# Four transformer blocks on one core: a new order of work in the thin attentions

## The chip, the core and the metric

The kernel runs on one core of a Trainium2 chip. A core has five engines with instruction streams of their own: TensorE (PE) multiplies matrices into PSUM, VectorE (DVE) and ScalarE (ACT) work element by element on SBUF and PSUM, GpSimd (POOL) works on SBUF, and SyncE (SP) issues transfers. Each runs its own instructions in order, and semaphores alone tie them together. The metric is the device time of one execution in microseconds.

## The reference

Four models are applied one after the other to x, 16 sequences of 128 tokens with 128 features, with a context of 120 tokens of 96 features for each sequence. Every model is made of layer norms, self-attention, cross-attention to the context and feed-forward layers, with residual sums. L0 and L2 are one block of self-attention, cross-attention and a gated feed-forward; L3 is four layers with a plain feed-forward; L1 is self-attention, feed-forward, cross-attention, feed-forward. All attentions have 16 heads. In L0, L2 and L3 a head is 64 wide, in L1 only 8, as its weights are 128 x 128:

```python
q = (x @ wq).reshape(B, T, num_heads, hd)
k = (ctx @ wk).reshape(B, S, num_heads, hd)
v = (ctx @ wv).reshape(B, S, num_heads, hd)
scores = jnp.einsum('bthd,bshd->bhts', q, k) / np.sqrt(hd).astype(x.dtype)
p = jax.nn.softmax(scores, axis=-1)
o = jnp.einsum('bhts,bshd->bthd', p, v).reshape(B, T, E)
return o @ wo + bo
```

## The kernel before, in words

The network is 22 stages in a row. The tokens stay in SBUF, and each stage walks over eight groups of two sequences. Each engine has its own program for each kind of stage, written out by hand: the order of the lines is the order of execution, and a pair of groups is the body of a loop.

The two attentions of L1 are called thin. A head of 8 columns is laid out in a space of 32 (`space`): 16 heads take 512 columns, of which 384 hold zeros from the zero-filled `w_raw`. The queries and keys of a group come in four chunks of 128 rows, v in one piece of 512 columns for each sequence. The weights are held as a high and a low part, and a product is made in three passes (`three_passes`, L1192 to L1195) into one PSUM bank.

Scores go by quads of four heads: eight quads a group, in four score banks, `score_ps[q % 4]`. A group Q begins with quads 0 to 3 already scored, and its quads 8 to 11 are quads 0 to 3 of the next group. For each quad DVE takes the row maximum (`row_max`, L843), ACT makes four exponentials with their sums (`exponentials`, L589), DVE the reciprocals (`inverse_sum`, L848), POOL multiplies (`normalise`, L471); PE transposes two quads at once (`transpose_probs`, L1237), ACT copies both (`evacuate_pT`, L599), PE multiplies with v (`weigh_values`, L1247), DVE copies the result (`evacuate_out`, L866) and PE projects it (`project_out`, L1261).

Between these steps of group g stand the q/k chunks and v of group g + 1: chunks 0 to 2 are copied by DVE (L853), chunk 3 by ACT (`evacuate_qk`, L576); v of the first sequence is copied by DVE (L859), of the second by ACT (`evacuate_v`, L581). The four chunks go to the banks of `thin_qk_bank` (L241); chunk 3 uses `score_ps[0]`, which is free when the exponentials of quad 4 are done, while chunk 0 uses a bank that is free when DVE has copied the output of pair 0. The eight PSUM banks are four score banks and the four halves of `pT_both`, which transposes, outputs, chunks, v, layer norm rows and projections share. `thin_group` of ACT is at L646, of DVE at L1010, of PE at L1439.

POOL's program of an attention is one function for thin and wide ones (`group`, L507). In the first six groups it also splits one sixth of the weights of the next attention into high and low part (`split_part`, L485, with L496 and L498). Behind each second group it makes the inverse deviations for the next stage (L449, L452), which wait for the statistics that DVE makes from the updated tokens (L734 to L747).

## Time and profile before

| what | value |
|---|---|
| timed runs | 2769.93, 2776.67, 2777.16 us |
| median | 2776.67 us |
| profiled execution | 2768.92 us |
| span of its instructions | 2767.1 us |
| granted clock of TensorE, mean | 0.993 |
| thin self-attention, loop | 433.95 to 571.65 us |
| thin cross-attention, loop | 625.54 to 768.50 us |

The span is the time from the first to the last instruction of the profiled execution; 1.8 us of its own time lie outside it. A timeline row has start, duration, engine, line, operation, tiles (out<-in), shape and count, and in brackets how long the engine had stood idle before it and what ended the wait. A grouped row has busy time and mean duration behind the first bar, idle time and what ended it behind the second. Numbers in the names of tiles are left out. PEclk is the granted clock of TensorE as a share of 2.4 GHz.

### The profile page before, as it was taken

The numbers are of one execution on the slowest core, as the hardware profiler recorded it, in microseconds if no ns is written. First come the engines' busy times: TensorE is split into PE (matmuls) and PEld (weight loads), VectorE is DVE, ScalarE is ACT, GpSimd is POOL, SyncE is SP. The second block draws the span as 40 slices with busy tenths as digits, with TensorE's granted clock in tenths as the row PEclk, the third lists the DMA queues.
The fourth block names the chain that finished last, engine by engine and source line by source line (L and its number), as shares of the span: only waits on it lengthen the run. The fifth ranks groups of instructions, "written<-read, shape, count | busy, mean of one in ns | idle before, by whom it ended". The sixth has DMA issues, their size and how long they took to land.

```text
span 2767.1 us, 94199 instructions
## 1 busy us (share of the span) xinstructions
PE 2678.1 (97%) x33408; PEld 2485.8 (90%) x33408; DVE 2177.6 (79%) x5284; ACT 2147.1 (78%) x8476; POOL 1347.1 (49%) x1484
## 2 busy tenths in 40 slices
PE   7999998888899999999999999999999999999999
PEld 7999997777789999999999999999999999999998
DVE  7787777777778787777878878887888777878876
ACT  5888777867868888768888778888688888688886
POOL 4545466544545444464444445454355444454443
PEclk9999999998999999999999999999999999999999
DMA  4000000001000000000000000000000000000000
GB/s 117 0 4 2 0 2 13 0 2 38 20 20 1 23 10 0 21 16 1 23 9 19 9 9 11 21 1 19 17 1 23 10 0 20 17 0 1 2 0 17
DMA packets 39784, 36.19 MB, mean 13 GB/s; under 512 B 13088, under 2 KB 33824, under 8 KB 39424
## 3 DMA queue, kind: packets, MB, share of 16 engines
q1 hardware_dynamic: 39552, 33.14, 4.6%
q8 instruction: 140, 2.29, 0.4%
q14 instruction: 92, 0.75, 0.1%
HBM read 32.09 MB, written 1.05 MB: 12 GB/s over the span
## 4 chain that ended last, share of the span: by engine, by line
PE 87%; issue 5%; POOL 4%; DVE 3%; ACT 1%; DMA 0%; POOLq 0%; DVEq 0%; SPq 0%; ACTq 0%
PE pT_both L1247 13%; PE score_ps L1222 13%; PE pT_both L1193 10%; PE pT_both L1195 8%; PE pT_both L1194 8%; PE pT_both L1237 8%; PE pT_both L1261 7%; PE score_ps L1261 6%; PE pT_both L1557 4%; PE score_ps L1193 3%; PE score_ps L1194 3%; PE score_ps L1195 3%; POOL probs L471 2%; PE pT_both L1189 1%; ACT probs L589 1%
## 5 line engine op out<-in xcount | busy, mean ns | idle before, releaser
L471 POOL TENSOR_TENSOR probs<-probs,rinv 128x480 f32<-128x480 f32 (+1 forms) x896 | 897.8, 1018 | 1067.4 <-DVE rinv L848 1058.2
L589 ACT ACTIVATE probs<-score_ps,negmax 128x128 f32<-128x128 f32 (+1 forms) x3584 | 1248.1, 398 | 80.5 <-DVE negmax L843 74.4
L589 ACT ACTIVATION_READ_ACCUMULATOR probs<-score_ps,negmax 128x1 f32 x3584 | 864.9, 241 | 0.0
L843 DVE TENSOR_REDUCE negmax<-score_ps 128x4 f32<-128x480 f32 (+1 forms) x896 | 544.2, 666 | 194.2 <-PE score_ps L1222 191.4
L599 ACT ACTIVATE pT<-pT_both 128x1024 f32<-128x1024 f32 (+1 forms) x448 | 439.9, 1023 | 220.8 <-PE pT_both L1237 211.3
L1222 PE MATMUL score_ps<-qkT 64*128 64x120 f32 (+3 forms) x7168 | 459.0, 279 | 1.7 <-ACT qkT L576 1.6
L1247 PE MATMUL pT_both<-pT,v_sb 120*64 120x128 f32 (+3 forms) x7168 | 422.5, 278 | 22.5 <-ACT pT L599 22.4
L1222 PEld LDWEIGHTS score_ps<-qkT 64*128 64x128 f32 (+1 forms) x7168 | 423.0, 190 | 11.9 <-issue 6.6
L1247 PEld LDWEIGHTS pT_both<-pT,v_sb 120*64 120x64 f32 (+3 forms) x7168 | 356.4, 133 | 55.2 <-ACT pT L599 27.1
L853 DVE TENSOR_SCALAR qkT<-pT_both 128x512 f32<-128x512 f32 (+1 forms) x526 | 352.5, 675 | 15.9 <-PE pT_both L1195 13.1
L1193 PE MATMUL pT_both<-h_lo,w_hi 128*128 128x256 f32 x963 | 287.0, 298 | 15.0 <-DVE outT L866 12.5
L866 DVE COPY outT<-pT_both 128x512 f32<-128x512 f32 (+1 forms) x448 | 273.0, 643 | 31.7 <-PE pT_both L1247 30.0
L1237 PE MATMUL pT_both<-ident,probs 64*120 64x64 f32 (+1 forms) x7168 | 276.9, 225 | 21.6 <-POOL probs L471 21.4
L1237 PEld LDWEIGHTS pT_both<-ident,probs 64*120 64x120 f32 (+1 forms) x7168 | 240.8, 137 | 60.5 <-issue 36.1
L1195 PE MATMUL pT_both<-h_hi,w_hi 128*128 128x256 f32 x963 | 273.2, 284 | 0.0
L1194 PE MATMUL pT_both<-h_hi,w_lo 128*128 128x256 f32 x963 | 272.6, 283 | 0.0
L1261 PEld LDWEIGHTS pT_both<-wo_sb,outT 128*128 128x128 f32 x1888 | 228.6, 193 | 9.4
L1261 PE MATMUL pT_both<-wo_sb,outT 128*128 128x128 f32 x1888 | 233.3, 277 | 0.0
L1193 PEld LDWEIGHTS pT_both<-h_lo,w_hi 128*128 128x128 f32 x963 | 184.9, 192 | 36.6 <-issue 20.2
L775 DVE TENSOR_SCALAR xhat<-xs,mv,rstd 128x128 f32 (+1 forms) x352 | 210.0, 636 | 7.9 <-issue 6.2
L1194 PEld LDWEIGHTS pT_both<-h_hi,w_lo 128*128 128x128 f32 x963 | 185.3, 192 | 0.0
L1195 PEld LDWEIGHTS pT_both<-h_hi,w_hi 128*128 128x128 f32 x963 | 184.6, 192 | 0.0
(83 smaller groups left out, 4808.2 us busy)
## 6 DMA issues: line engine op xcount, KB each, us to landing
w_raw<-L_xattn_w_qkv SPq DMA_DIRECT2D x12, 512.0 KB, 4.8
w_raw<-L_xattn_w_kv SPq DMA_DIRECT2D x8, 384.0 KB, 5.9
wo_sb<-L_xattn_w_sa_o SPq DMA_DIRECT2D x8, 256.0 KB
w_raw<-L_xattn_w_q SPq DMA_DIRECT2D x4, 512.0 KB, 4.2
wo_sb<-L_xattn_w_ca_o SPq DMA_DIRECT2D x8, 256.0 KB
obias<-out_biases SPq DMA_DIRECT2D x1, 1408.0 KB, 12.8
w_raw<-L_xattn_Wq SPq DMA_DIRECT2D x2, 512.0 KB, 5.0
wo_sb<-L_xattn_Wo SPq DMA_DIRECT2D x4, 256.0 KB
```

Source lines behind the costliest of these rows:

```text
L471: nc.gpsimd.tensor_tensor(p, p, r, ALU.mult).then_inc(probs_ready, 1)
L589: e = nc.scalar.activation(probs[:, q % 4, h, 0:keys], score_ps[q % 4][:, h, 0:keys], ACT.Exp, bias=negmax[:, q % 4, h:h + 1], accum_out=s ...
L599: nc.scalar.activation(dst, both[0:keys, :, :].rearrange("p half (n s) -> p half n s", s=64), ACT.Copy).then_inc(pT_ready, 2)
L843: nc.vector.tensor_reduce(negmax[:, q % 4, :], score_ps[q % 4][:, :, 0:keys], AX.X, ALU.max, negate=True).then_inc(negmax_ready, 1)
L853: nc.vector.tensor_scalar(qkT[:, c, 0:GN + GB * a.keys], bank[:, 0:GN + GB * a.keys], a.root_scale, None, ALU.mult).then_inc(dve_qk_ready, ...
L1193: nc.tensor.matmul(dst, l_hi, r_lo, start=True, stop=False)
L1194: nc.tensor.matmul(dst, l_lo, r_hi, start=False, stop=False)
L1195: return nc.tensor.matmul(dst, l_hi, r_hi, start=False, stop=True)
L1222: m = nc.tensor.matmul(score_ps[(2 * r + odd) % 4][:, h, 0:a.keys], qkT[lo:lo + a.space, c, i * S:(i + 1) * S], qkT[lo:lo + a.space, c, GN ...
L1237: m = nc.tensor.transpose(halves(both[:, half, :])[0:keys, odd, h, :], probs[rows, q % 4 + odd, h, 0:keys], ident[rows, rows])
L1247: m = nc.tensor.matmul(av_ps[q // 2 % 2][lo:lo + a.space, a.out_cols(h)], v_sb[0:a.keys, q // 4, c * 128 + lo:c * 128 + lo + a.space], pT[ ...
L1261: m = nc.tensor.matmul(bank[:, 0:D], outT[:, slot, c, :], wo_sb[:, a.slot, c, :], start=(c == 0), stop=(c == a.chunks - 1))
```

## The change

Five edits, all for the thin attentions only.

- PE makes chunk 3, the one that ACT copies, ahead of chunks 0 to 2, as soon as the exponentials of quad 4 are done; the outputs of pair 1 come between. ACT copies it between the exponentials of quads 5 and 6 instead of 6 and 7.
- PE's transposes of quads 2 and 3 stand ahead of the value matmuls of pair 0.
- DVE makes the reciprocals of quads 4 and 5 and the output copy of pair 1 earlier.
- POOL's weight split stands at the end of a group instead of at its start.
- v is made without its zero columns: the three passes read the 16 x 8 columns that are not zero, the bank holds 128 columns, and the copies spread them to the 32-wide spaces of `v_sb`. What stands between them in `v_sb` is left from earlier stages and meets zero rows of `wo_sb`. ACT copies v behind quad 10 instead of ahead of it.

The two new functions that the copies of v use, and the split on POOL:

```diff
+        def made_v(a, bank):
+            if a.thin:
+                return bank[0:a.keys, 0:HEADS * THIN].rearrange("p (h e) -> p h e", e=THIN)
+            return bank[0:a.keys, :]
...
+        def kept_v(a, v):
+            if a.thin:
+                return v_sb[0:a.keys, v // 2, 0:HEADS * a.space].rearrange("p (h e) -> p h e", e=a.space)[:, :, 0:THIN]
+            return v_sb[0:a.keys, v // 2, (v % 2) * 512:(v % 2) * 512 + 512]
...
-                    if part is not None and following is not None:
+                    if part is not None and following is not None and not a.thin:
                         split_part(following, part, par)
...
+                    if part is not None and a.thin:
+                        split_part(following, part, par)
```

The order on ACT:

```diff
                     exponentials(Q + 5, 5, a.keys)
+                    evacuate_qk(a, g + 1, 3, thin_qk_bank(3))
                     exponentials(Q + 6, 6, a.keys)
-                    evacuate_qk(a, g + 1, 3, thin_qk_bank(3))
                     exponentials(Q + 7, 7, a.keys)
...
+                    exponentials(Q + 10, 10, a.keys)
                     evacuate_v(a, a.number * 32 + (g + 1) * 4 + 2, 2, free_ps[1])
-                    exponentials(Q + 10, 10, a.keys)
                     exponentials(Q + 11, 11, a.keys)
```

The passes of v on PE, in `project_v`:

```diff
+                if a.thin:
+                    def narrow(w):
+                        return w[0:a.rows, a.slot, 2, 0:HEADS * a.space]\
+                            .rearrange("p (h e) -> p h e", e=a.space)[:, :, 0:THIN]
+                    three_passes(bank[0:a.keys, 0:HEADS * THIN].rearrange("p (h e) -> p h e", e=THIN),
+                                 s_hi[:, par, rows], s_lo[:, par, rows], narrow(w_hi), narrow(w_lo))\
+                        .then_inc(v_in_psum, a.counts)
+                    return
```

On PE, the start of a thin group before (`pT_both0` and `pT_both1` are the two pairs of banks, `score_ps0` the first score bank; the rows with ISA and REGISTER_ALU are waits and counters):

```order
L1243 ISA
L1247 MATMUL pT_both0<-pT,v_sb 32x128 x8
L1454 ISA
L1237 MATMUL pT_both1<-ident,probs 128x64 x16
L1456 REGISTER_ALU
L1457 REGISTER_ALU
L1193 MATMUL pT_both0<-h_lo,w_hi 128x256
L1194 MATMUL pT_both0<-h_hi,w_lo 128x256
L1195 MATMUL pT_both0<-h_hi,w_hi 128x256
```

The same place in the changed kernel, whose line numbers are 12 to 22 higher on PE:

```order
L1475 ISA
L1259 MATMUL pT_both1<-ident,probs 128x64 x16
L1265 ISA
L1269 MATMUL pT_both0<-pT,v_sb 32x128 x8
L1478 REGISTER_ALU
L1479 REGISTER_ALU
L1205 MATMUL score_ps0<-h_lo,w_hi 128x256
L1206 MATMUL score_ps0<-h_hi,w_lo 128x256
L1207 MATMUL score_ps0<-h_hi,w_hi 128x256
```

The transposes have passed the value matmuls, and the first chunk behind them is the one in `score_ps0`, chunk 3, where chunk 0 in `pT_both0` stood.

On DVE, the start of a thin group before:

```order
L866 COPY outT<-pT_both 128x256
L842 ISA
L843 TENSOR_REDUCE negmax<-score_ps 128x4 x2
L847 REGISTER_ALU
L848 RECIPROCAL rinv<-sums 128x4
L852 ISA
L853 TENSOR_SCALAR qkT<-pT_both 128x512
L864 REGISTER_ALU
L866 COPY outT<-pT_both 128x256
```

And in the changed kernel:

```order
L878 COPY outT<-pT_both 128x256
L860 ISA
L861 RECIPROCAL rinv<-sums 128x4
L855 REGISTER_ALU
L856 TENSOR_REDUCE negmax<-score_ps 128x4 x2
L876 REGISTER_ALU
L878 COPY outT<-pT_both 128x256
L860 REGISTER_ALU
L861 RECIPROCAL rinv<-sums 128x4
L865 ISA
L866 TENSOR_SCALAR qkT<-pT_both 128x512
```

The reciprocal of quad 4 has passed two row maxima, and the output copy of pair 1 and the reciprocal of quad 5 have passed the copies of chunks 0 and 1.

## Rows read from the trace of the kernel before

**Rows 1.** The page, section 1: busy time of the engines.

```profile
PE 2678.1 (97%) x33408; PEld 2485.8 (90%) x33408; DVE 2177.6 (79%) x5284; ACT 2147.1 (78%) x8476; POOL 1347.1 (49%) x1484
```

**Rows 2.** Stretches: us; PE, PEld, DVE, ACT, POOL busy (instructions); PEclk, DMA, GB/s.

```profile
452.98:472.42 19.44, 16.22 (x242) 13.71 (x241) 15.34 (x38) 16.27 (x73) 10.81 (x12) 1.00 0.01 3
472.42:492.57 20.15, 16.10 (x244) 13.58 (x243) 15.23 (x38) 16.36 (x72) 11.96 (x14) 1.00 0.00 0
...
511.83:533.11 21.28, 17.52 (x243) 14.67 (x242) 15.35 (x38) 16.49 (x73) 11.98 (x14) 0.92 0.00 0
533.11:552.34 19.23, 16.31 (x243) 13.79 (x242) 14.96 (x38) 16.27 (x73) 10.79 (x12) 1.00 0.00 0
552.34:571.65 19.31, 16.21 (x243) 13.69 (x242) 15.54 (x40) 16.34 (x73) 10.16 (x12) 1.00 0.01 2
...
646.80:665.72 18.92, 16.09 (x242) 13.59 (x242) 15.06 (x40) 16.08 (x72) 10.40 (x12) 1.00 0.01 1
665.72:688.97 23.25, 19.67 (x234) 15.89 (x233) 15.23 (x40) 16.43 (x73) 11.89 (x14) 0.73 0.00 0
688.97:710.77 21.80, 19.23 (x250) 16.62 (x251) 15.28 (x40) 16.03 (x70) 10.36 (x11) 0.90 0.00 0
710.77:730.59 19.82, 15.78 (x242) 13.28 (x242) 15.35 (x40) 16.15 (x73) 11.83 (x14) 1.00 0.00 0
...
749.51:768.50 18.99, 16.04 (x243) 13.52 (x242) 15.11 (x40) 16.07 (x73) 9.74 (x12) 1.00 0.01 2
```

**Rows 3.** Grouped lines of ACT in six intervals of the self-attention, 452.98 to 571.65.

```profile
L589 ACT ACTIVATE probs<-score_ps,negmax 128x128 f32<-128x128 f32 x193 | 68.5, 388 | 2.7 <-DVE negmax L843 2.7
...
L599 ACT ACTIVATE pT<-pT_both 128x1024 f32<-128x1024 f32 x25 | 26.1, 1042 | 6.2 <-PE pT_both L1237 6.2
L576 ACT ACTIVATE qkT<-score_ps 128x512 f32<-128x512 f32 x6 | 3.6, 597 | 5.9 <-PE score_ps L1195 5.9
L581 ACT ACTIVATE v_sb<-pT_both 128x512 f32<-128x512 f32 x6 | 3.6, 597 | 5.9 <-PE pT_both L1195 5.9
```

**Rows 4.** Timeline of POOL in the even group from 472.42.

```profile
476.30 0.20 POOL L449 TENSOR_TENSOR ve<-mv,eps 128x4 f32<-128x4 f32 x1 [2.10 <-DVE mv L747]
...
477.74 0.61 POOL L496 CAST w_hi<-w_raw  x1
...
479.77 1.04 POOL L471 TENSOR_TENSOR probs<-probs,rinv 128x512 f32<-128x512 f32 x1
```

**Rows 5.** Timeline of PE: transposes of quads 4 and 5 in four groups.

```profile
521.28 0.71 PE L1237 MATMUL pT_both<-ident,probs 64*128 64x64 f32 x16 [1.31 <-POOL probs L471]
...
560.96 0.28 PE L1237 MATMUL pT_both<-ident,probs 64*128 64x64 f32 x2 [0.76 <-POOL probs L471]
...
675.09 0.68 PE L1237 MATMUL pT_both<-ident,probs 64*120 64x64 f32 x16 [1.34 <-POOL probs L471]
...
720.12 0.30 PE L1237 MATMUL pT_both<-ident,probs 64*120 64x64 f32 x3 [1.34 <-POOL probs L471]
```

**Rows 6.** Timeline of PE: passes of a q/k chunk and of v.

```profile
558.13 0.28 PE L1195 MATMUL pT_both<-h_hi,w_hi 128*128 128x256 f32 x1
558.25 0.28 PE L1193 MATMUL pT_both<-h_lo,w_hi 128*128 128x256 f32 x1
...
567.23 0.40 PE L1195 MATMUL pT_both<-w_hi,h_hi 128*128 128x512 f32 x1
567.46 0.40 PE L1193 MATMUL pT_both<-w_lo,h_hi 128*128 128x512 f32 x1
```

**Rows 7.** Grouped lines of DVE in six intervals of the cross-attention, 646.8 to 768.5.

```profile
L866 DVE COPY outT<-pT_both 128x256 f32<-128x256 f32 x24 | 10.1, 421 | 8.5 <-PE pT_both L1247 7.6 <-issue 0.7
...
L790 DVE TENSOR_TENSOR c_lo<-ctx_sb,c_hi 96x240 fp32r<-96x240 f32 x5 | 5.4, 1073 | 0.2
...
L859 DVE COPY v_sb<-pT_both 120x512 f32<-120x512 f32 x6 | 4.2, 692 | 3.7 <-PE pT_both L1195 3.7
```

**Rows 8.** Timeline of DVE in the group from 552.34.

```profile
557.31 0.17 DVE L848 RECIPROCAL rinv<-sums 128x4 f32<-128x4 f32 x1
```

More of the change, by code:

```diff
@@ L580, in evacuate_v @@
                 act.wait_ge(v_in_psum, n + a.counts)
-                nc.scalar.activation(v_sb[0:a.keys, v // 2, (v % 2) * 512:(v % 2) * 512 + 512],
-                                     bank[0:a.keys, :], ACT.Copy).then_inc(v_ready, a.counts)
+                nc.scalar.activation(kept_v(a, v), made_v(a, bank), ACT.Copy).then_inc(v_ready, a.counts)
             def exponentials(Q, q, keys):
@@ L858, in evacuate_v @@
                 dve.wait_ge(v_in_psum, n + a.counts)
-                nc.vector.tensor_copy(v_sb[0:a.keys, v // 2, (v % 2) * 512:(v % 2) * 512 + 512],
-                                      bank[0:a.keys, :]).then_inc(v_ready, a.counts)
+                nc.vector.tensor_copy(kept_v(a, v), made_v(a, bank)).then_inc(v_ready, a.counts)
             def evacuate_out(a, n, m):
@@ L1029, in thin_group @@
                     evacuate_out(a, n, 0)
+                    inverse_sum(Q + 4, 4)
                     row_max(Q + 6, 6, a.keys)
                     row_max(Q + 7, 7, a.keys)
-                    inverse_sum(Q + 4, 4)
+                    evacuate_out(a, n + 1, 1)
+                    inverse_sum(Q + 5, 5)
                     qk(0)
-                    evacuate_out(a, n + 1, 1)
                     qk(1)
-                    inverse_sum(Q + 5, 5)
                     qk(2)
@@ L1452, in thin_group @@
                     scores(a, 3)
-                    weigh_values(a, n, 0)
                     pe.wait_ge(y_taken, y_before + 1)
                     transpose_probs(Q + 2, 2, a.keys)
+                    weigh_values(a, n, 0)
                     pe.wait_ge(hT_ready, a.stage * NG + g + 2)
+                    pe.wait_ge(exp_ready, Q + 5)
+                    qk(3)
+                    weigh_values(a, n + 1, 2)
                     pe.wait_ge(outT_ready, n + 2)
                     qk(0)
-                    weigh_values(a, n + 1, 2)
                     qk(1)
                     qk(2)
-                    pe.wait_ge(exp_ready, Q + 5)
-                    qk(3)
                     pe.wait_ge(outT_ready, n + 3)
```

## The prediction

> **What bounds the kernel now.** I read the page first, then the busy time of stretches, the grouped lines of ScalarE (ACT), and the timeline of TensorE (PE), GpSimd (POOL) and VectorE (DVE) inside one group.
>
> The page says that PE is busy for 97% of the span [rows 1], and for most of the kernel that is the bound. The two thin attentions are the exception. A group of a thin attention is the stretch from one copy of pT for quads 0 and 1 to the next, and there are seven such intervals in each of the two: [rows 2] shows ten of the fourteen. An undisturbed one takes 19.44, 19.23 or 19.31 us in the self-attention (mean 19.33) and 18.92 or 18.99 us in the cross-attention. In none of them is an engine full: in the interval from 552.34, PE has a matmul in flight for 16.21 us of 19.31, ACT is busy for 16.34, DVE for 15.54 and POOL for 10.16. So a chain of waits that goes round all four engines sets the length, and the question is where the fullest of the in-order engines, ACT, stands idle.
>
> [Rows 3] answer that for six intervals, 452.98 to 571.65: ACT waits 6.2 us ahead of the copies of pT, 5.9 ahead of the copy of the q/k chunk (L576), 5.9 ahead of the copy of v (L581) and 2.7 ahead of exponentials. That is 20.7 us, or 3.45 per group: 1.03 for pT, 0.98 for the chunk, 0.98 for v, 0.45 for the row maximum of quad 8. The first three end with a matmul group of PE.
>
> Two disturbances lie on top. The even groups from 472.42 (20.15 us) and from 710.77 (19.82) are 0.8 to 0.9 us longer than their neighbours at a full clock. And three intervals have a lower mean clock: 0.92 from 511.83 (21.28 us), 0.73 from 665.72 (23.25) and 0.90 from 688.97 (21.80).
>
> **The change, part by part.**
>
> *Chunk 3 first.* It is written into the score bank of quad 4, so it needs only that quad's exponentials; today PE makes it last of four and ACT waits 5.9 / 6 = 0.98 us for it. Ahead of the other chunks it is done while ACT still has a pT copy and quad 5 to do, so I let the whole 0.98 go. What could be late next on ACT is the row maximum of quad 6; DVE makes it right behind outT 0 and one reciprocal, before the chunk's copy would end.
>
> *v behind exponential 10.* ACT does a quad's exponentials before it asks for v, and a quad is longer than the wait: the other 0.98 goes.
>
> *v at 128 columns.* ACT's copy: 1024 elements take 1042 ns and 512 take 597 [rows 3], 0.87 ns an element, so 128 take 597 - 384 x 0.87 = 263: 0.33 us less. DVE's copy: 256 elements take 421 ns and 512 take 692 [rows 7], about 290 for 128, 0.4 less; DVE waits in front of and behind it, so I cost it at nothing. PE: passes of 512 columns start 0.23 us apart (567.23, 567.46), passes of 256 columns 0.12 apart (558.13, 558.25) [rows 6]. No pass of 128 columns of this kind is in the trace. Its bounds are 0.23, if narrow strided reads cost what the wide ones do, and below 0.12; I take 0.12, the nearest row, as the loading of 128 weight columns stays. Six passes then save 6 x 0.11 = 0.66 us of PE, all of it in front of the scores of quad 12 and the output projections, and by that in front of the transposes that ACT waits for next; I count it as what keeps PE up with the faster ACT, not a second time. TensorE: Matmul & The Clock Gate in the Trainium skill, section Back-to-back issue gap, gives 134 cycles for 128 columns, 56 ns; by it, as an estimate, the six passes would save 6 x 0.18 = 1.1 us, at most 0.4 more per group. The rows show no such spacing.
>
> *Transposes ahead of values.* The transposes of quads 2 and 3 no longer stand behind 16 value matmuls. They also wait for the last normalised probabilities of the group before and for the output sums, so I count none of the 1.03. The values of pair 0 end some 0.6 us later, and DVE takes them later; its statistics of the group before are the cover, as outT 0 follows them today without a gap. If that cover were gone, 0.6 per group would be lost.
>
> *Reciprocals earlier on DVE.* Reciprocal 4 stands at 557.31, behind two row maxima [rows 8], and POOL's first normalisation of the group behind it. Now both come about 1.2 us sooner. That pays for a wait that would otherwise grow: PE waits 0.76 us at 560.96 for those probabilities [rows 5], and with ACT two waits sooner the row maximum of quad 8 comes late. I let that wait grow by 0.3.
>
> Per group of the self-attention: 0.98 + 0.98 + 0.33 - 0.3 = 2.0 us. Bounds: 1.0, if one of the two waits comes back somewhere else, and 2.3. Seven intervals: **14.0 us**.
>
> In six of the seven cross groups DVE also splits the context between reciprocal 6 and the row maximum of quad 8, and the subtraction alone takes 1073 ns [rows 7]. Today that lies beside PE's and ACT's waits. With those gone I put 0.6 of it on the path (bounds 0 and 1.07): 6 x 1.4 + 2.0 = **10.4 us**.
>
> *Splits at the end of a group.* In an even group POOL splits weights (from 477.74 on) between the inverse deviation and the first normalisation, which starts at 479.77 [rows 4]. That is 7.35 us behind the group's start at 472.42. In the split-free group from 552.34, reciprocal 4 is done at 557.48, 5.1 us behind the start. PE waits 1.31 and 1.34 us for it in such groups, 0.76 in the other [rows 5]. Now the split stands directly behind the last normalisation, where POOL idles until the statistics come (2.10 us ahead of 476.30). Four intervals (472.42, 511.83, 665.72, 710.77) lose 0.82 to 0.87 us: 4 x 0.85 = **3.4 us**. The queue behind a split is the inverse deviation; its reader is the next stage, so only normalisation 4, behind both, could be late, by less than the split's 2 us.
>
> *The clock.* The mean clock is below 1 in three loop intervals [rows 2]; the levels are 1.2 and 2.4 GHz. In 511.83 and 665.72 PE had just waited 1.31 and 1.34 us for probabilities (521.28, 675.09) when the clock fell; the third (688.97) is the tail of the second fall. The cost against an even group at full clock: 21.28 - 20.15 = 1.13, 23.25 - 19.82 = 3.43, and 21.80 - 18.95 = 2.85: 7.4 us. A wait as long, 1.34 at 720.12, saw no fall, so it is a draw each time; shorter waits saw none in these loops. The splits' move takes the long waits away, so I count the **7.4 us**. The same page of the Trainium skill, section Loop structure matters more than you think, says that the loop decides whether matmuls stay warm and that waits between bursts let the clock fall. The trace agrees with it in the two falls named; by that rule this term comes back in full.
>
> **The sum.** 14.0 + 10.4 + 3.4 + 7.4 = 35.2 us. From the profiled execution's 2768.92 us: 2733.7. That execution is faster than all three timed runs (2769.93, 2776.67, 2777.16), and the median lies 7.75 us above it. What those runs lost is not on record; falls of the clock are the likeliest. I add half of it, 4 us: **2738 us**.
>
> **The rivals.**
>
> 1. *The wait moves.* PE's wait for POOL's probabilities takes the place of the two that go, and a group gains about half: 1.0 in the self-attention and 0.7 in the cross-attention, 7 x 1.7 = 11.9, with the 3.4 of the splits but without the clock: 2768.9 - 15.3 + 4 = 2758. For it: that wait is the one on PE that the change touches only indirectly. Against it: POOL is busy for only about 10 to 12 us of a group, and its first work comes earlier by both edits.
> 2. *Narrow v is no cheaper on PE.* 0.66 us per group come back in front of the output projections; about half is hidden now that ACT asks later: 14 x 0.33 = 4.6, 2743 us. For it: 32-byte pieces at a stride are shown by no row. Against it: 256 columns take half of 512.
> 3. *The change doesn't shorten the loop.* The chain from the last exponentials through reciprocal, normalisation, transposes and the pT copy (ACT's largest wait, 6.2 us) already holds every group, and the waits that go reappear there: within 8 us of 2769 to 2773. Against it: it is 1.03 of 3.45 us per group, and ACT has work on both sides of it.
> 4. *Slower, by the clock.* v loses 384 of 512 columns in six passes a group, and the low level of 1.2 GHz, now a matter of two falls, becomes the rule in both loops. A group at mean clock 0.73 costs 3.4 us more: 14 x 3.4 = 48 on 2768.9 - 27.8 + 4 = 2745 gives 2793 us. It decides from 11 such groups on. For it: the clock did fall in these loops. Against it: both stood behind a long wait, and those shrink.
>
> **How the numbers follow.** A difference under 0.3%, 8 us, can't be told from no change here. The forecast has a chance of 0.52, with its own range of 2718 to 2748; rival 1 has 0.20, rival 2 0.10, rival 3 0.08, rival 4 0.05; 0.05 is left for a larger gain, below 2718. Faster: 0.52 + 0.20 + 0.10 + 0.05 = 0.87; same 0.08; slower 0.05. A range of 2718 to 2760 leaves out 0.05 below and 0.13 above.
>
> **What would show it.** ACT's idle time ahead of L576's and L581's successors near zero, ahead of pT still about 1 us a group; odd and even groups equally long, about 17.3 us in the self-attention and 17.6 in the cross-attention; PE's wait ahead of the transposes of quads 4 and 5 at most 0.8 us; v passes 0.12 us apart; a clock of 1.00 in all loop intervals. It would be wrong if the wait of exponentials for row maxima rose by 1 us or more, if v's passes stayed 0.23 us apart, or if the clock fell in most groups.

## The result, and the profile after

The changed kernel takes 2763.65 us in the median of ten runs (2756.96 to 2781.47), the kernel before 2777.41 beside it (2766.16 to 2785.52). The ratio is 0.9956, with an interval of 0.9937 to 0.9975: 0.44% faster, where 1.4% was forecast, and above the forecast range, which ended at 2760. The profiled execution took 2762.96 us, with a span of 2761.2 (before 2768.92 and 2767.1), and PE is as busy as in [rows 1]:

```profile
PE 2684.3 (97%) x33408; PEld 2496.7 (90%) x33408; DVE 2160.0 (78%) x5284; ACT 2140.7 (78%) x8476; POOL 1347.2 (49%) x1484
```

The fourteen intervals answer to [rows 2]. Here are nine of them, from the busy time of stretches of the changed kernel: start and end, length, then PE, PEld, DVE, ACT and POOL, PEclk, DMA share, GB/s.

```profile
431.02:451.69 20.67, 17.61 (x228) 14.79 (x229) 15.13 (x37) 15.73 (x71) 10.64 (x12) 0.75 0.19 23
451.69:469.08 17.39, 15.35 (x243) 13.14 (x242) 14.47 (x38) 15.72 (x72) 10.86 (x12) 1.00 0.01 3
469.08:488.70 19.62, 17.46 (x240) 14.83 (x239) 14.18 (x38) 16.07 (x73) 12.47 (x14) 0.84 0.00 0
488.70:508.41 19.71, 17.92 (x241) 15.53 (x242) 14.22 (x38) 15.83 (x70) 10.61 (x11) 0.85 0.00 0
508.41:528.28 19.87, 17.94 (x244) 15.63 (x245) 14.12 (x38) 15.62 (x72) 11.78 (x14) 0.88 0.00 0
528.28:545.54 17.26, 15.31 (x243) 13.12 (x242) 14.06 (x38) 15.72 (x72) 10.85 (x12) 1.00 0.00 0
...
637.60:657.76 20.16, 17.87 (x241) 15.47 (x242) 14.22 (x40) 15.64 (x73) 10.71 (x12) 0.84 0.01 2
...
698.44:719.68 21.24, 18.40 (x241) 15.93 (x241) 14.51 (x40) 15.87 (x70) 11.57 (x13) 0.82 0.00 0
719.68:739.85 20.17, 17.88 (x241) 15.48 (x242) 14.08 (x40) 15.65 (x71) 10.43 (x11) 0.84 0.00 0
```

Read the PEclk column first. Where it is 1.00 a group lasts 17.39 or 17.26 us, 2 us less than the 19.33 of [rows 2], as forecast. But it is 1.00 in only two of the fourteen; in the other twelve it is 0.75 to 0.90, and the groups last 18.9 to 21.3 us. From here on "low time" is what a stretch spends at 1.2 GHz: twice its length times what the mean clock lacks to 1. In the loops of the two profiled executions it was about 27 us before and is about 81 us now.

What ACT waits for in six intervals of the self-attention answers to [rows 3]; grouped lines, idle time behind the second bar:

```profile
L602 ACT ACTIVATE probs<-score_ps,negmax 128x128 f32<-128x128 f32 x193 | 69.4, 413 | 4.7 <-DVE negmax L856 4.7
...
L612 ACT ACTIVATE pT<-pT_both 128x1024 f32<-128x1024 f32 x24 | 25.4, 1060 | 12.5 <-PE pT_both L1259 12.5
L590 ACT ACTIVATE qkT<-score_ps 128x512 f32<-128x512 f32 x6 | 3.7, 621 | 0.0
L595 ACT ACTIVATE v_sb<-pT_both 128x128 f32<-128x128 f32 x6 | 2.0, 334 | 0.0
```

The two waits that the change aimed at, 5.9 us each, are gone. The wait for transposes has doubled, 6.2 to 12.5: PE, which makes them, works at half its clock for part of these groups (where it doesn't, in the same groups of e7 below, the wait is 6.6).

One such fall, in the group of the cross-attention from 719.68. First stretches of the changed kernel, then its timeline of PE (start, duration, engine and line, operation, tiles, shape, count; in brackets the wait ahead):

```profile
732.00:734.30 2.30, 0.68 (x16) 0.57 (x16) 1.92 (x5) 2.30 (x10) 1.32 (x3) 1.00 0.00 0
734.30:735.10 0.80, 0.76 (x18) 0.57 (x18) 0.05 (x1) 0.80 (x6) 0.69 (x1) 0.98 0.00 0
735.10:741.90 6.80, 6.80 (x50) 6.13 (x50) 3.32 (x9) 5.52 (x29) 1.98 (x2) 0.50 0.01 2
741.90:745.00 3.10, 3.10 (x57) 2.60 (x55) 1.69 (x8) 0.77 (x4) 2.46 (x3) 1.00 0.00 0
```

```profile
731.14 0.64 PE L1269 MATMUL pT_both<-pT,v_sb 120*32 120x128 f32 x16
732.48 0.68 PE L1259 MATMUL pT_both<-ident,probs 64*120 64x64 f32 x16 [0.70 <-POOL probs L483]
734.34 0.65 PE L1269 MATMUL pT_both<-pT,v_sb 120*32 120x128 f32 x16 [1.17 <-ACT pT L612]
734.91 0.35 PE L1205 MATMUL pT_both<-w_lo,c_hi 96*120 96x128 f32 x1
735.07 0.39 PE L1206 MATMUL pT_both<-w_hi,c_lo 96*120 96x128 f32 x1
735.26 0.41 PE L1207 MATMUL pT_both<-w_hi,c_hi 96*120 96x128 f32 x1
735.46 0.40 PE L1205 MATMUL pT_both<-w_lo,c_hi 96*120 96x128 f32 x1
```

PE waits 0.70 us for normalised probabilities ahead of the transposes of quads 6 and 7, then 1.17 us for ACT's copy of them, and 0.7 us later the clock is at 0.50 and stays there for 6.8 us. The passes of v, first 0.16, are then 0.20 apart. Nothing here is a long wait; PE has no wait over 1.5 us in either loop. In the cross-attention the clock falls 20.5 us apart, in nearly the same place of each group (653.1, 673.6, 694.1, 714.6, 735.1, 755.5); most of these groups last 20.2 to 20.5 us, nearly the distance of two falls.

### The profile page after: what moved, and what is told of

It reads as the page before. It is cut to its first block, busy times and chain, and to the rows that moved or that the text cites. A ratio compares the mean times of both kernels' runs of the same rounds, so it can differ in the third digit from the quotient of the medians.

```text
span 2761.2 us, 94193 instructions
## 1 busy us (share of the span) xinstructions
PE 2684.3 (97%) x33408; PEld 2496.7 (90%) x33408; DVE 2160.0 (78%) x5284; ACT 2140.7 (78%) x8476; POOL 1347.2 (49%) x1484
## 4 chain that ended last, share of the span: by engine, by line
PE 91%; DVE 3%; ACT 2%; issue 2%; POOL 1%; DVEq 0%; DMA 0%; SPq 0%; POOLq 0%; ACTq 0%
PE score_ps L1244 14%; PE pT_both L1269 14%; PE pT_both L1205 10%; PE pT_both L1207 8%; PE pT_both L1206 8%; PE pT_both L1259 8%; PE pT_both L1283 8%; PE score_ps L1283 6%; PE pT_both L1579 4%; PE score_ps L1205 3%; PE score_ps L1206 3%; PE score_ps L1207 3%; PE pT_both L1201 1%; ACT probs L602 1%; ACT pT L612 1%
## 5 line engine op out<-in xcount | busy, mean ns | idle before, releaser
L602 ACT ACTIVATION_READ_ACCUMULATOR probs<-score_ps,negmax 128x1 f32 x3584 | 874.6, 244 | 0.0
L1259 PEld LDWEIGHTS pT_both<-ident,probs 64*120 64x120 f32 (+1 forms) x7168 | 243.4, 138 | 54.5 <-issue 27.8
L1283 PEld LDWEIGHTS pT_both<-wo_sb,outT 128*128 128x128 f32 x1888 | 239.2, 200 | 9.9
L1283 PE MATMUL pT_both<-wo_sb,outT 128*128 128x128 f32 x1888 | 244.0, 285 | 0.0
L840 DVE TENSOR_TENSOR xs<-pT_both,xs 128x128 f32 (+3 forms) x198 | 65.8, 332 | 154.2 <-PE pT_both L1283 132.0
L1205 PE MATMUL score_ps<-h_lo,w_hi 128*128 128x256 f32 x605 | 179.5, 297 | 6.8 <-ACT gate L725 3.3
```

The source lines that it names most:

```text
L602: e = nc.scalar.activation(probs[:, q % 4, h, 0:keys], score_ps[q % 4][:, h, 0:keys], ACT.Exp, bias=negmax[:, q % 4, h:h + 1], accum_out=s ...
L1205: nc.tensor.matmul(dst, l_hi, r_lo, start=True, stop=False)
L1259: m = nc.tensor.transpose(halves(both[:, half, :])[0:keys, odd, h, :], probs[rows, q % 4 + odd, h, 0:keys], ident[rows, rows])
L1283: m = nc.tensor.matmul(bank[:, 0:D], outT[:, slot, c, :], wo_sb[:, a.slot, c, :], start=(c == 0), stop=(c == a.chunks - 1))
```

## The experiments

The theories, in the order in which they came:

- A: v's narrow passes make the clock fall. B: the new order, or the shorter group as such, does.
- C: it falls behind PE's waits in the second half of a group, the ones seen above. D: it comes of the shorter group, wherever the waits are.
- G, against C: what counts is how much PE does in a group, not where.

All fourteen runs beside the two kernels. The ratio is to the kernel before, timed beside each; the two loops are the seven intervals of each thin attention in the profiled execution, with their low time. "Clock" is the mean granted clock of an execution, in the median over the timed ones; that of the kernel before is from the executions beside e1 to e14.

| kernel | median us | ratio (interval) | clock | self us (low) | cross us (low) |
|---|---|---|---|---|---|
| before | 2777.41 | | 0.989 to 0.992 | 137.7 (3) | 143.0 (24) |
| changed | 2763.65 | 0.9956 (0.9937 to 0.9975) | 0.985 | 133.8 (31) | 141.9 (50) |
| e1_wide_passes | 2759.74 | 0.9947 (0.9927 to 0.9967) | 0.989 | 131.8 (14) | 143.3 (41) |
| e2_half_passes | 2760.26 | 0.9947 (0.9928 to 0.9965) | 0.986 | 127.3 (10) | 144.2 (53) |
| e3_narrow_only | 2770.7 | 0.9984 (0.9959 to 1.001) | 0.986 | 137.9 (21) | 148.7 (49) |
| e4_order_only | 2767.4 | 0.9978 (0.9962 to 0.9995) | 0.988 | 131.9 (10) | 145.5 (47) |
| e5_maxima_first | 2758.33 | 0.9932 (0.9908 to 0.9957) | 0.985 | 143.7 (51) | 136.0 (44) |
| e6_filled_wait | 2743.32 | 0.9873 (0.9834 to 0.9912) | 0.9925 | 124.3 (8) | 136.6 (35) |
| e7_both | 2735.12 | 0.984 (0.9812 to 0.9868) | 0.997 | 126.4 (7) | 122.0 (6) |
| e8_rows_in_wait | 2750.12 | 0.9889 (0.9857 to 0.9921) | 0.9895 | 129.7 (16) | 131.2 (29) |
| e9_split_first | 2771.52 | 0.9975 (0.9958 to 0.9991) | 0.985 | 135.2 (26) | 148.6 (53) |
| e10_chunk_last | 2744.02 | 0.9876 (0.9848 to 0.9903) | 0.996 | 130.9 (7) | 128.9 (14) |
| e11_wide_v | 2742.98 | 0.9874 (0.9847 to 0.9902) | 0.9975 | 129.1 (3) | 126.0 (6) |
| e12_before_filled | 2779.69 | 1.0013 (0.9991 to 1.0035) | 0.991 | 139.9 (3) | 152.4 (36) |
| e13_filled_behind | 2769.17 | 0.9981 (0.9959 to 1.0002) | 0.987 | 134.4 (17) | 145.2 (46) |
| e14_two_passes | 2741.36 | 0.9865 (0.9822 to 0.9909) | 0.993 | 126.2 (10) | 126.0 (17) |

The last two columns are of one execution each, and executions of one kernel differ: the profiled one of the kernel before (2768.92) is 8.5 us faster than the median, that of e5 (2769.41) 11 us slower. A difference in these columns is no more than what one pair of executions shows.

### Which part brought the falls: e1 to e4

In e1 the passes of v make 512 columns again, and the copies stay narrow; e2 makes 256 (`V_MADE` is 32 in e1 and 16 in e2).

```diff
-                            .rearrange("p (h e) -> p h e", e=a.space)[:, :, 0:THIN]
+                            .rearrange("p (h e) -> p h e", e=a.space)[:, :, 0:V_MADE]
```

> The changed kernel with one thing undone: PE makes v with passes of 512 columns again, zeros included; the copies still take only the 16 x 8 columns that count. Theory A (the narrow passes took PE's work out of the stretch from the values of quads 6 and 7 to the output projections, and the clock falls behind that stretch): the falls inside the two loops go, from 10 in the changed kernel to 2 or fewer; the undisturbed groups take 0.2 to 0.5 us longer than its 17.3 us, about 17.7; the 14 loop intervals lose about 275.7 - 14 x 17.75 = 27 us, and the time is about 2763 - 27 = 2736 us. Theory B (the new order or the shorter group as such makes the clock fall): about as many falls as in the changed kernel, and a time of 2763 to 2770 us.

> The changed kernel with passes of 256 columns for v (8 that count and 8 zeros of each head's 32), copies as in the changed kernel. If spacing is set as in the rows of q/k chunks, these passes stand 0.12 us apart, as near as the 0.11 of the narrow ones, so a group at the full clock takes 17.3 to 17.4 us. Theory A: fewer falls in the loops than the changed kernel's 10, and a time between 2732 (none) and 2755 us. Theory B: as many falls, 2760 to 2768 us.

e3 is the kernel before with only the edits of v. e4 is the changed kernel without the narrow passes and copies:

```diff
-            if a.thin:
-                return bank[0:a.keys, 0:HEADS * THIN].rearrange("p (h e) -> p h e", e=THIN)
...
-                if a.thin:
-                    def narrow(w):
...
-                        .then_inc(v_in_psum, a.counts)
-                    return
```

> The kernel before with the narrow v alone (passes, bank and copies); the order on all engines as before, the split at the start of a group. Theory A: the clock falls in most groups, more than the 2 falls of the kernel before in its loops and 60 us or more at the low level in the whole execution; a group at full clock takes about 18.5 us, one with a fall 20.5 to 21.5; the time is 2768 to 2785 us, no better than before. Theory B: no more falls than before, each group 0.5 to 0.7 us shorter, about 2769 - 8 = 2761 us on the profiled execution's basis.

> The changed kernel with v wholly as before, passes and copies of 512 columns: the four edits of the order alone. Theory A: 2 falls or fewer in the loops; ACT's and DVE's longer copies of v add 0.3 us to the groups of the kernel with wide passes and narrow copies, so 17.9 to 18.1 us, and a time of about 2740 us. Theory B: falls as in the changed kernel, 2768 to 2775 us.

In the profiled executions A holds in the self-attention: the low time is 31 us with narrow passes and 14, 10 and 10 with wider ones (e1, e2, e4), and narrow v on the old order raises it from 3 to 21 (e3). In the cross-attention A fails: 50 us with narrow passes, 41, 53 and 47 with wider ones. Over all timed executions the clock is 0.986 with narrow v alone (e3), 0.988 with the new order alone (e4) and 0.985 with both, where the kernel before has 0.991 beside them: both parts of the change bring falls, the order alone fewer by this measure, and undoing one doesn't take them all away. What e1, e2, e4 and the changed kernel share in the cross-attention is the pair of waits shown above; that is theory C.

### Taking the waits away: e5 to e8

e5 takes the first of them away. In the cross-attention DVE makes reciprocal 7 behind the split of the context, so POOL and PE get it late; it moves ahead, and the row maxima of the next quads with it.

```diff
+                    inverse_sum(Q + 7, 7)
+                    row_max(Q + 8, 8, a.keys)
+                    row_max(Q + 9, 9, a.keys)
+                    normalise_rows(st, ga, pa)
...
-                    if a.cross and not last_pair:
-                        split_context(ga, par)
-                        context_rest(ga, par, a.turn * NG + ga)
-                    normalise_rows(st, ga, pa)
...
-                    inverse_sum(Q + 7, 7)
-                    row_max(Q + 8, 8, a.keys)
-                    row_max(Q + 9, 9, a.keys)
...
+                    if a.cross and not last_pair:
+                        split_context(ga, par)
+                        context_rest(ga, par, a.turn * NG + ga)
```

e6 leaves DVE as it is and puts five matmuls into the second wait; they add work, and what they write is written over.

```diff
                     transpose_probs(Q + 6, 6, a.keys)
+                    for _ in range(5):
+                        nc.tensor.matmul(av_ps[1][0:a.keys, :], (c_hi if a.cross else h_hi)[:, 1 - par, 0:a.keys],
+                                         w_hi[0:a.rows, a.slot, 2, 0:512], start=True, stop=True)
                     weigh_values(a, n + 3, 6)
```

e7 has both edits. e8 has e5's order and moves work that is needed anyway into the wait, two transposes:

```diff
                     transpose_probs(Q + 6, 6, a.keys)
+                    pe.wait_ge(outT_ready, n + 4)
+                    if not last_pair:
+                        transpose_rows(a.stage, g + 2, av_ps[0])
...
                     weigh_values(a, n + 3, 6)
                     project_v(a, 1 - par, 0, free_ps[0])
                     project_v(a, 1 - par, 2, free_ps[1])
-                    pe.wait_ge(outT_ready, n + 4)
-                    if not last_pair:
-                        transpose_rows(a.stage, g + 2, av_ps[0])
```

> The changed kernel, with VectorE's queue in the thin loops put in another order: the reciprocal of quad 7 and the row maxima of quads 8 and 9 stand ahead of the normalised rows and of the split of the context. Theory C (the clock falls behind the new waits of TensorE in the second half of a group: 0.5 to 0.9 us ahead of the transposes of quads 6 and 7 in the cross-attention, then 1.17 to 1.28 us ahead of the values of quads 6 and 7): the first of these waits goes, the second stays, so the falls in the cross-attention become fewer and its seven intervals go from 141.9 us to about 134; the self-attention, which has hardly any of the first wait, stays near 133; total about 2756. Theory D (the falls come of the group being shorter, wherever the waits are): the clock falls as often as before, the cross-attention stays within 1.5 us of 141.9, total 2762 to 2765.

> The changed kernel, with five passes of 512 columns, whose result is written over, put on TensorE between the transposes of quads 6 and 7 and their values: some 1.15 us of work (0.23 apart) in a wait of 1.17 to 1.28 us. They are added work and take no wait off the path. Theory C: the falls in the loops mostly go, groups come down to 17.3 to 17.6 us in both loops (the self-attention's seven to 122 to 125, the cross-attention's to 124 to 132), total 2735 to 2748. Theory D: the falls stay, groups stay at 19 to 20.5, total 2762 to 2768 with up to 0.2 us a group lost to the added work.

> The two edits together: VectorE's order and the five passes in TensorE's wait. Theory C: no fall is left in either loop, all groups 17.2 to 17.6 us, total 2731 to 2742. Theory D: no better than the better of the two alone, 2760 or more.

> The changed kernel with VectorE's order as in the one before the last, and with the two transposes of the next rows moved on TensorE from behind the passes of v into the wait ahead of the values of quads 6 and 7: work that is needed anyway, 0.2 to 0.4 us of it. Theory C: the wait is cut by a third only, falls become fewer than with VectorE's order alone but do not go; total 2745 to 2756. Theory D: as with VectorE's order alone, within 2 us.

e5 went half against C. In its profiled execution the cross-attention gained 6 us, but the self-attention lost 10, with a fall in each group. That execution took 2769.41 us; the median of e5 is 5 us below the changed kernel's, with intervals of the ratio that overlap. The timeline of PE in e5 says what moved: the transposes of quads 6 and 7 come sooner, and the wait behind them, for a copy that ACT makes no sooner, grows from the changed kernel's 1.28 to 1.46 us.

```profile
508.71 0.64 PE L1268 MATMUL pT_both<-pT,v_sb 128*32 128x128 f32 x16 [1.46 <-ACT pT L612]
```

e6 and e7 came out as C has it in their totals, and theory D, by which the falls stay, fails. Two details missed: the cross-attention of e6 takes 136.6 us, where 124 to 132 were expected, and in e7, where no fall was expected, the first interval of each loop still has a lower clock (0.84 and 0.82). Timeline of PE in e7, the same place: five passes where the wait was, and values 6 and 7 behind them without one.

```profile
480.25 0.71 PE L1258 MATMUL pT_both<-ident,probs 64*128 64x64 f32 x16
480.89 1.43 PE L1498 MATMUL pT_both<-w_hi,h_hi 128*128 128x512 f32 x5
482.43 0.64 PE L1268 MATMUL pT_both<-pT,v_sb 128*32 128x128 f32 x16
```

Stretches of e7: the clock is 1.00 in all but the first interval of each loop.

```profile
451.59:468.97 17.38, 16.64 (x248) 13.98 (x247) 13.85 (x38) 15.70 (x73) 10.85 (x12) 1.00 0.01 3
468.97:486.51 17.54, 16.53 (x247) 13.89 (x246) 13.40 (x38) 15.81 (x73) 11.99 (x14) 1.00 0.00 0
...
665.33:682.39 17.06, 16.27 (x248) 13.65 (x247) 13.75 (x41) 15.46 (x72) 10.36 (x12) 1.00 0.00 0
682.39:699.69 17.30, 16.25 (x248) 13.65 (x247) 13.69 (x41) 15.58 (x72) 11.53 (x14) 1.00 0.00 1
```

In e6, which keeps the first wait, falls behind the first group of a loop are left in the cross-attention alone, at 674.9 and 715.9; both lie in that wait (0.69 us ahead of 675.08 and of 715.99). Stretches of e6, two undisturbed groups and a disturbed one:

```profile
628.33:645.87 17.54, 16.26 (x247) 13.68 (x247) 14.15 (x40) 15.51 (x72) 10.40 (x12) 1.00 0.01 3
645.87:663.42 17.55, 16.27 (x247) 13.70 (x247) 14.07 (x40) 15.62 (x73) 11.57 (x14) 1.00 0.00 0
663.42:684.60 21.18, 20.07 (x245) 16.46 (x245) 14.47 (x40) 15.89 (x73) 10.89 (x12) 0.77 0.00 0
```

e7 is the fastest kernel of this study: five added matmuls in each of fourteen groups, and 2735.12 us, with a ratio whose interval lies wholly below that of the changed kernel. e8 lies between, 2750.12, with the order that C gave: part of the wait filled, part of the falls gone.

### The prediction's terms on a steady clock: e9 to e11

With the clock out of the way, each of these undoes one part of the change in e7: POOL's split at the start of a group (e9), chunk 3 last on PE and ACT (e10), passes and copies of v as before (e11, the edit of e4). On POOL and PE, e9 and e10:

```diff
-                    if part is not None and following is not None and not a.thin:
+                    if part is not None and following is not None:
                         split_part(following, part, par)
...
-                    if part is not None and a.thin:
-                        split_part(following, part, par)
```

```diff
-                    pe.wait_ge(exp_ready, Q + 5)
-                    qk(3)
                     weigh_values(a, n + 1, 2)
                     pe.wait_ge(outT_ready, n + 2)
                     qk(0)
                     qk(1)
                     qk(2)
+                    pe.wait_ge(exp_ready, Q + 5)
+                    qk(3)
```

> The kernel with both edits (VectorE's order, five passes in TensorE's wait; 2735.12), with one part of the change undone: GpSimd splits the weights at the start of an even group again. By the prediction's term the even groups (four of the fourteen intervals, 17.38 to 17.54 us in the self-attention and 17.07 in the cross-attention) grow by 0.85 us, 3.4 us in all, total 2738 to 2739, more if TensorE's longer wait for the normalised probabilities brings falls back. The rival: the split is hidden now that reciprocal 4 comes earlier; even groups within 0.2 us, total within 1.5 us of 2735.

> The kernel with both edits, with another part undone: chunk 3 is made last of four again, and ScalarE copies it behind exponential 6. By the prediction's term (0.98 us a group) undisturbed groups go from 17.1 to 17.6 us to 18.0 to 18.5, total 2747 to 2750. The rival: the same slack stands elsewhere on ScalarE's way round and the order of the chunk is worth under 0.3 us a group; total below 2740.

> The kernel with both edits, with v wholly as before: passes of 512 columns and copies of 512 elements. By the prediction (0.33 us of ScalarE's copy, and 0.33 of the 0.66 us of passes by its second rival) groups grow by 0.33 to 0.66 us, 4.6 to 9.2 in all, total 2740 to 2745, with no more falls than the base. The rival: beside the waits that are left the narrow v is worth nothing at a full clock; groups within 0.15 us, total within 2 us of 2735.

e10 and e11 cost 8.9 and 7.9 us (2744.02 and 2742.98 less 2735.12; by the ratios, 10.0 and 9.4). Stretches of e10, then of e11, beside the same groups of e7 (17.54, 17.06):

```profile
470.51:488.62 18.11, 16.98 (x248) 14.30 (x247) 13.24 (x39) 15.86 (x73) 12.03 (x14) 1.00 0.00 0
...
672.95:690.72 17.77, 16.66 (x247) 13.96 (x247) 13.48 (x40) 15.58 (x72) 10.44 (x12) 1.00 0.00 1
```

```profile
468.88:487.23 18.35, 17.29 (x246) 14.35 (x247) 13.86 (x38) 16.21 (x71) 11.99 (x14) 1.00 0.00 0
...
668.35:686.11 17.76, 17.05 (x246) 14.09 (x247) 14.07 (x40) 15.86 (x71) 10.41 (x12) 1.00 0.00 0
```

Chunk 3 first is worth 0.5 to 0.9 us a group, v 0.7 to 0.9. The two rivals, by which either part is worth next to nothing at a full clock, did not hold.

e9 cost 36.4 us, ten times what was put on it. Timeline of POOL in e9, an even group that starts at 508.49, and of PE behind it:

```profile
512.94 0.20 POOL L461 TENSOR_TENSOR ve<-mv,eps 128x4 f32<-128x4 f32 x1 [2.10 <-DVE mv L758]
513.40 1.02 POOL L464 TENSOR_TENSOR rstd<-ve,half 128x4 f32 x1 [0.26 <-POOL ve L461]
514.38 0.61 POOL L508 CAST w_hi<-w_raw  x1
515.17 1.29 POOL L510 TENSOR_TENSOR w_lo<-w_raw,w_hi  x1 [0.17 <-POOL w_hi L508]
516.41 4.04 POOL L483 TENSOR_TENSOR probs<-probs,rinv 128x512 f32<-128x512 f32 x4
```

```profile
518.60 0.71 PE L1256 MATMUL pT_both<-ident,probs 64*128 64x64 f32 x16 [2.39 <-POOL probs L483]
```

The first normalisation starts 7.92 us behind the group's start, where e7 has it at 510.05, 6.26 behind 503.79. PE then waits 2.39 us, and 1.8 us after the wait, at 520.4, the clock falls. The four intervals of e9 that hold such a group and aren't the first of a loop (from 469.21, 508.49, 669.86 and 713.09) have a mean clock of 0.73 to 0.84. Stretches of e9, one of them and the odd one behind it:

```profile
508.49:530.22 21.73, 19.15 (x245) 15.56 (x244) 12.91 (x37) 16.27 (x73) 11.68 (x14) 0.84 0.00 0
530.22:547.77 17.55, 16.84 (x249) 14.21 (x250) 13.74 (x39) 15.61 (x71) 11.13 (x12) 1.00 0.00 0
```

It lasts 4.2 us longer than e7's 17.57 beside it. Most of the cost is the clock's: the low time of the loops is 79 us here and 13 in e7. With the split back at its old place, the rest of the change and e7's two edits together come to 0.25%.

### The wait, or the work: e12 to e14

e12 puts the five passes into the kernel before, ahead of the transposes of quads 4 and 5, where the prediction had seen the falls start.

> The kernel before, with five passes of 512 columns, whose result is written over, put on TensorE ahead of the transposes of quads 4 and 5, where it waits 0.76 to 1.34 us for normalised probabilities. The prediction put 7.4 us on the falls behind these waits: if that was right the falls in the loops go, and the total comes down by 4 to 8 us, to 2768 to 2772, with groups of 18.9 to 20.2 us. The rival: the falls in these loops come of other waits too, or the added passes make the shorter wait (0.76) last 0.4 us longer in every other group; total 2774 to 2780.

The rival held: 2779.69, no difference that can be told. The undisturbed odd groups grew by 0.4 us or so (19.68 where 19.23 was), and the falls of the cross-attention were no fewer in the profiled execution. One came behind a wait of 2.68 us at the filled place, ahead of 638.86, which five passes don't fill; one behind a wait of 1.45 ahead of values 6 and 7, before 712.24. So e12 isn't a clean test: the added passes also make this second wait longer, 1.45 to 1.47 us in most groups, where the kernel before mostly has 1.18.

e13 takes e5 and puts the five passes where PE does not wait, behind those of v; e14 is e7 with `range(2)`.

```diff
                     project_v(a, 1 - par, 2, free_ps[1])
                     pe.wait_ge(outT_ready, n + 4)
+                    for _ in range(5):
+                        nc.tensor.matmul(av_ps[0][0:a.keys, :], (c_hi if a.cross else h_hi)[:, 1 - par, 0:a.keys],
+                                         w_hi[0:a.rows, a.slot, 2, 0:512], start=True, stop=True)
```

> The changed kernel with VectorE's order as in the kernel with both edits, and the same five passes of 512 columns a group, but outside the wait: behind the passes of v, ahead of the transposes of the next rows, where TensorE doesn't wait. Theory C (it is the wait ahead of the values of quads 6 and 7 that brings the clock down): the wait of 1.4 us stays, the falls stay in most groups as with VectorE's order alone, and the passes add up to 1.15 us to a group; total 2758 to 2775, groups of 19.5 to 21 us. Theory G (it is how much TensorE does in a group): the falls go as with the passes in the wait, groups last 17.3 to 18.5 us, total 2735 to 2751.

> The kernel with both edits, with two of the five passes in TensorE's wait: 0.46 of some 1.45 us filled, about 1.0 us of it left in one piece. Theory C, if a wait of 1.0 us in a group brings the clock down: falls in most groups, total 2750 to 2760. If it doesn't, and only the longer ones do: few falls, total 2735 to 2742. Theory G: between the two, in proportion to the passes, about 2749.

Theory G fails. With the same work outside the wait the time is 2769.17, 34 us above e7, and the wait of 1.45 us is there. Timeline of PE, then stretches, of e13:

```profile
716.01 0.64 PE L1268 MATMUL pT_both<-pT,v_sb 120*32 120x128 f32 x16 [1.45 <-ACT pT L612]
...
717.50 2.43 PE L1502 MATMUL pT_both<-w_hi,c_hi 96*120 96x512 f32 x5
```

```profile
489.86:508.04 18.18, 16.36 (x246) 13.99 (x247) 13.00 (x38) 15.80 (x71) 10.55 (x12) 1.00 0.00 0
...
701.67:723.49 21.82, 19.73 (x246) 16.73 (x247) 13.44 (x40) 15.69 (x71) 11.51 (x13) 0.81 0.00 0
```

The added work isn't without effect: the low time of the self-attention is 17 us here and 51 in e5. But in the cross-attention it is 46 against 44, in one execution each. In e14 two passes leave half of the wait; timeline of PE:

```profile
497.92 0.73 PE L1498 MATMUL pT_both<-w_hi,h_hi 128*128 128x512 f32 x2
499.45 0.65 PE L1268 MATMUL pT_both<-pT,v_sb 128*32 128x128 f32 x16 [0.80 <-ACT pT L612]
```

With 0.80 us the self-attention has no fall from its second interval to its sixth, as in e7, and the cross-attention lost 11 us of low time behind its first interval, where e5 lost 36; the time is 2741.36. Filling a part of the wait gives most of the gain: 17 of the 23 us from e5 to e7.

## Why the prediction was wrong, point by point

**The terms of a group: right in sum, at a full clock.** There a group of the self-attention lasts 17.26 to 17.39 us (forecast 17.3), and one of the cross-attention 17.54 and 17.55 in e6, which has the order of the change on all engines (forecast 17.6). ACT's waits ahead of chunk 3 and v are 0.0. Its wait for row maxima rose from 2.7 to 4.7 us in six intervals, 0.33 a group, where 0.3 was put. The passes of v are 0.11 us apart at a full clock, where 0.12 of [rows 6] was taken; timeline of PE in the changed kernel:

```profile
465.84 0.28 PE L1207 MATMUL pT_both<-w_hi,h_hi 128*128 128x128 f32 x1
465.95 0.27 PE L1205 MATMUL pT_both<-w_lo,h_hi 128*128 128x128 f32 x1
```

**Their shares: off.** Undone alone, chunk 3 costs about 0.7 us in the self-attention where 0.98 was put, and v 0.8, where its copy's 0.33 was counted and the 0.66 us of passes were not. That the sum held is partly luck: one was too high and the other too low. In e11 ACT still copies v behind quad 10, so its 0.8 is the price of the width alone; the 0.98 put on that later copy was not undone by itself and is not shown.

**The splits: the place right, the size far off.** Even groups lose most of their extra: 17.54 beside 17.28 in e7. But 0.85 a group is what they cost in a kernel whose groups are 19 us long and where PE waited 1.3 us for them. In e9 PE waits 2.39 us, falls follow, and undoing the move costs 36.4 us, not 3.4.

**The clock: the step that failed, and by its sign.** The prediction read the falls at 522.8 and 676.4 as the work of the 1.31 and 1.34 us waits of [rows 5], saw that the change takes these away, and counted 7.4 us as gained. That "shorter waits saw none in these loops" was true of the profiled execution and was taken as a property of short waits. It is not. Nor did the length of a wait decide there: PE waited 2.00 us ahead of 636.34 and 1.47 ahead of 487.01, and no fall followed. The prediction counted three intervals with a lower clock; the trace had a fourth, the first of the cross-attention, by a fall that began at 621.75; a stretch of the kernel before:

```profile
625.54:646.80 21.26, 17.59 (x234) 14.61 (x235) 15.52 (x33) 16.10 (x71) 10.80 (x12) 0.85 0.32 89
```

And the timed executions of that kernel have a clock of 0.989 to 0.992 in the median, where the profiled one had 0.993. The wait ahead of the values of quads 6 and 7 stood in the kernel before too; timeline of PE there, two groups at a full clock:

```profile
566.09 0.64 PE L1247 MATMUL pT_both<-pT,v_sb 128*32 128x128 f32 x16 [1.17 <-ACT pT L599]
...
725.08 0.64 PE L1247 MATMUL pT_both<-pT,v_sb 120*32 120x128 f32 x16 [1.45 <-ACT pT L599]
```

In the changed kernel it is 1.17 to 1.47 us, no longer than before; what stands around it has changed, and the clock is below 1 in twelve of fourteen intervals. Filling it, with the other wait cut too, gives the forecast's time: e7's 2735.12 beside 2738. In the profiled executions the loops take 275.7 us in the changed kernel and 248.5 in e7. Some 3 of the 27 us between them are DVE's new order in e7 (full-clock groups of the cross-attention of 17.06 to 17.30 us, 17.54 and 17.55 in e6); the rest is what the falls cost, and near all of the 26 us that the forecast missed.

The timed executions say the same without any added work. Those of the changed kernel go from 2756.96 us at a clock of 0.987 to 2781.47 at 0.977; as an estimate, a straight line through the ten comes to about 2729 us at a clock of 1, and lines through those of the kernel before, beside e1 to e14, to 2753 to 2756. So at a full clock the change is worth some 25 us, where the first three terms of the sum put 27.8. The measured gain is 13.8: falls of the clock, more of them than in the kernel before, took back some 11 us, where the clock's term gave 7.4.

The Trainium skill, TensorE: Matmul & The Clock Gate, section A second HAM failure mode: psum-queue depth-cycling, describes short idle gaps between groups of matmuls, frequent enough to make the clock swing between its levels; the changed kernel's trace agrees, with 0.70 and 1.17 us, but the kernel before had gaps of such sizes too and few falls. The prediction had weighed another rule of that page, on loop structure, and by it only the longest waits.

**The rivals.** The fourth, slower by the clock, had much of the mechanism (v's narrow passes, and a low level that "becomes the rule in both loops") and a chance of 0.05. What it had wrong is the depth: it put 0.73 on each group, and most of the real ones stand at 0.82 to 0.88 and lose 2.1 to 4 us against e7's, so the shorter group still pays for them. The first gave 2758, but the wait it speaks of did not grow, so that its number lies nearest is luck: PE waits 0.41 us ahead of the transposes of quads 4 and 5 in the group from 451.69, and for DVE's copy of a chunk.

**What stays open.** Why a wait of 1.17 us is followed by a fall in the changed kernel and was not in the one before. It isn't the waiting as a whole: PE waits 0.83, 0.62, 1.18 and 0.21 us in the group from 646.80 of the kernel before, at a full clock, and 0.42, 0.70 and 1.17 in that from 719.68 of the changed one, which has a fall. Narrow passes behind it are a part (e1 to e3, self-attention), the wait of 0.7 us ahead of it another (e6 against e7, cross-attention), and neither is the whole.

## What to carry to other kernels

Where several engines pass work round in a short loop, a change that shortens it also changes where TensorE idles, and the granted clock has to be read per group, before the waits, and over several executions: one of the kernel before hid how often its clock fell. If groups at a full clock have the forecast length and the others don't, look for the waits in the stretch ahead of each fall, all of them and not the longest, and fill them: first with work that is needed (e8), and if none can be moved there, with matmuls whose result is thrown away (e7).

## What was not expected of the hardware

- PE doesn't keep 2.4 GHz in these loops though no wait in them is above 1.5 us; with five added matmuls in one wait it does in the self-attention from its second interval on (e6, 20 us faster than the changed kernel), and with the other wait cut too in both loops (e7, 28.5 us faster, with 16.64 us of matmuls in flight in a group of 17.38 where the changed kernel has 15.35 in 17.39).
- The same five matmuls behind v, where PE doesn't wait, leave the falls in the cross-attention and cost time (e13).
- A cut of the wait from 1.46 us (e5) to 0.80 was enough in the self-attention, from its second interval to its sixth (e14).
- In the cross-attention of the changed kernel the falls come 20.5 us apart in groups of 20.2 to 21.3 us, so each group meets one in nearly the same place; whether the loop sets that distance is not shown.
